# Causal mask of an attention second pass: a minimum on DVE in PSUM in place of mask products on PE

## What was changed

In the second pass the mask products are gone and the first score product opens the accumulation. When a group's scores are in its two banks, DVE takes the minimum of the four diagonal blocks (2 banks x 2 blocks x 128 columns) with a tile `keep` that holds -1e30 where the mask is and 3e38 elsewhere, in place in PSUM; ACT's exponential waits for that (`kept`) and no longer for the score products (`sT_ps`). On PE the scores of the second group no longer come after both groups' mask products, but after its own wait. `keep` is one more load of 64 KB at the start of layer 1. The first pass keeps its mask products.

```diff
+        keep = sb("keep", [P, P])
...
-        sT_ps, exp_ready = S("sT_ps", HP), S("exp_ready", HP)
+        sT_ps, exp_ready, kept = S("sT_ps", HP), S("exp_ready", HP), S("kept", HP)
...
-            for t, s in ((ident[:], "ident"), (work[:, 0:P], "mask"), (cs[:], "cs"), (b12[:], "b12")):
+            for t, s in ((ident[:], "ident"), (work[:, 0:P], "mask"), (keep[:], "keep"), (cs[:], "cs"), (b12[:], "b12")):
...
                 elif step == "weigh":
                     for g in (2 * i, 2 * i + 1):
-                        wait(act, sT_ps, b, g + 1)
+                        wait(act, kept, b, g + 1)
                         if g == 0 and not last(b):
                             wait(act, rpl_ready, b + 1, KT)
...
+                elif step == "weigh":
+                    for g in (2 * i, 2 * i + 1):
+                        wait(dve, sT_ps, b, g + 1)
+                        s = bank[:, 2 * (g % 2):2 * (g % 2) + 2].rearrange("p r (c n) -> p r c n", c=2)[:, :, :, 0:P]
+                        dve.tensor_tensor(s, s, keep[:].unsqueeze(1).unsqueeze(1).broadcast_to([P, 2, 2, P]), ALU.min
+                                          ).then_inc(kept.sem, 1)
                 elif step == "divide":
                     wait(dve, pv_done, b, 2 * i + 2)
...
                     else:
                         before(pe, fh_ready, b, 2 * (g + 1))
                     for r in range(2):
-                        diagonal(o(g, r), maskb, identb)
-                for g in pairs:
-                    for r in range(2):
-                        pe.matmul(o(g, r)[:, 0:T], Ks[ps(r), g, 0:P], Qs[ps(r), g, 0:T], start=False, stop=False,
+                        pe.matmul(o(g, r)[:, 0:T], Ks[ps(r), g, 0:P], Qs[ps(r), g, 0:T], start=True, stop=False,
                                   skip_group_check=True)
                     for r in range(2):
                         ins = pe.matmul(o(g, r)[:, T:3 * P], Ks[ps(r), g, P:T], Qs[ps(r), g, P:T],
...
+        "keep": f(np.where(mask < 0, np.float32(-1e30), np.float32(3e38)).T),
```

More of the change, by code:

```diff
@@ L1157, in _ @@
         def _(act):
-            act.wait_ge(const_in.sem, 64)
+            act.wait_ge(const_in.sem, 80)
             act.copy(identb[:], ident[:]).then_inc(set_up.sem, 1)
@@ L1249, in _ @@
         def _(dve):
-            dve.wait_ge(const_in.sem, 64)
+            dve.wait_ge(const_in.sem, 80)
             for row in (32, 96):
```

## What the kernel has to compute

```python
q, k, v = (proj(wq), proj(wk), proj(wv))       # (B, 32, T, 16), T = 256
q = _apply_rope(q, sin, cos)
k = _apply_rope(k, sin, cos)
scores = jnp.einsum('bnth,bnsh->bnts', q, k) * (1.0 / math.sqrt(h))
causal = jnp.tril(jnp.ones((T, T), dtype=bool))
scores = jnp.where(causal, scores, -jnp.inf)
attn = jax.nn.softmax(scores, axis=-1)
out = jnp.einsum('bnts,bnsh->bnth', attn, v)
...
x = x + ga * _L1_attn_ref(h, L1_attn_wq, L1_attn_wk, L1_attn_wv, L1_attn_wo)
h = _layernorm(x, axis=-1) * (1 + cb) + sb
x = x + gb * _L1_ffn_ref(h, L1_ffn_w12, L1_ffn_b12, L1_ffn_w3, L1_ffn_b3)
```

## The kernel as it stood

| | |
|---|---|
| median of 3 runs | 1708.79 us (1708.37 to 1710.09) |
| profiled execution, its own time | 1716.29 us |
| its span in the trace | 1714.5 us |
| PE busy | 1370.4 us (80%) |
| DVE busy | 1156.5 us (67%) |
| ACT busy | 669.7 us (39%) |
| POOL busy | 361.1 us (21%) |
| mask products of both passes, L1378 | 512 of 282 / 273 ns each (overlapping) |
| exponential L1223, 128x768 from PSUM | 128 of 808 ns |
| normalisation L1267, 128x512 | 538 ns, two in a row |
| layer 1 in the span | from about 1047 us to the end |

### Its profile

The page is one execution under the profiler, slowest core; times in us unless marked ns, Lnnn a source line. Parts: engine busy times, 40 slices in busy tenths (PEclk is TensorE's granted clock), DMA queues, the critical chain, the costliest instruction groups (busy, mean ns, idle before and its releaser), DMA issues. The chain is left out here.

```text
span 1714.5 us, 23835 instructions
## 1 busy us (share of the span) xinstructions
PE 1370.4 (80%) x9154; PEld 1023.5 (60%) x9154; DVE 1156.5 (67%) x1100; ACT 669.7 (39%) x1321; POOL 361.1 (21%) x351
## 2 busy tenths in 40 slices
PE   5627588887989797978892268999999999998896
PEld 1115476676767575756671245677777777676665
DVE  4559999999999999998734425646464646453432
ACT  2256354555555464634321304242424242424141
POOL 0002120404040402111002111323232323232112
PEclk9758799899989899999995668999999999999797
DMA  9431111111121121210004644343434352525110
GB/s 377 143 124 50 62 69 62 63 73 38 50 92 50 61 81 61 81 49 32 1 19 151 145 64 119 70 114 73 109 70 113 66 114 65 117 51 119 26 40 19
DMA packets 62025, 140.77 MB, mean 82 GB/s; under 512 B 14417, under 2 KB 32337, under 8 KB 53777
## 3 DMA queue, kind: packets, MB, share of 16 engines
q1 hardware_dynamic: 61968, 140.00, 28.5%
HBM read 113.76 MB, written 25.69 MB: 81 GB/s over the span
## 5 line engine op out<-in xcount | busy, mean ns | idle before, releaser
L670 DVE TENSOR_TENSOR_SCAN l_w<-l_dA,l_w 128x2048 f32<-128x2048 f32 x64 | 282.5, 4414 | 1.3 <-ACT l_dA L524 0.4
L727 PE MATMUL ys<-l_w,l_ident 128*128 128x256 f32 x1024 | 251.4, 402 | 38.0 <-DVE l_w L676 38.0
L727 PEld LDWEIGHTS ys<-l_w,l_ident 128*128 128x128 f32 x1024 | 206.1, 203 | 89.1 <-DVE l_w L676 43.2
L524 ACT ACTIVATE l_dA<-l_dt,l_A 128x255 f32<-128x255 f32 x512 | 210.5, 500 | 46.5 <-DVE l_dt L657 44.8
L743 PE MATMUL gu<-l_h2h,w 128*128 128x256 f32 (+1 forms) x704 | 190.2, 308 | 13.5 <-POOL l_h2l L504 6.9
L743 PE MATMUL gu<-l_h2l,w 128*128 128x256 f32 (+1 forms) x704 | 174.0, 285 | 0.0
L753 PE MATMUL op<-w,l_hh 128*128 128x512 f32 (+1 forms) x352 | 170.6, 614 | 0.0
L1304 DVE TENSOR_REDUCE l_nm<-l_bank 128x6 f32<-128x768 f32 x128 | 118.1, 952 | 75.2 <-PE l_bank L1399 74.8
L488 POOL TENSOR_TENSOR l_mr<-l_mv,l_minus_one 128x2 f32<-128x2 f32 x16 | 34.9, 2182 | 623.3 <-DVE l_mv L625 622.5
L743 PEld LDWEIGHTS gu<-l_h2h,w 128*128 128x128 f32 (+1 forms) x704 | 134.0, 190 | 27.1 <-issue 10.4
L676 DVE TENSOR_TENSOR l_w<-l_w,l_Cb 128x2048 f32<-128x2048 f32 x64 | 148.2, 2315 | 0.0
(11 more groups left out here) (190 smaller groups left out, 2705.9 us busy)
## 6 DMA issues: line engine op xcount, KB each, us to landing
l_Bb<-s_bc SPq DMA_DIRECT2D x16, 1024.0 KB, 4.6
l_Cb<-s_bc SPq DMA_DIRECT2D x16, 1024.0 KB, 6.8
wm<-in_wmod SPq DMA_DIRECT2D x6, 2048.0 KB, 13.5
l_Qs<-s_qk SPq DMA_DIRECT2D x96, 128.0 KB, 5.0
l_Ks<-s_qk SPq DMA_DIRECT2D x96, 128.0 KB, 7.0
raw<-in_w SPq DMA_DIRECT2D x8, 1024.0 KB, 13.0
s_qk<-l_rph SPq DMA_DIRECT2D x32, 256.0 KB, 2.2
s_qk<-l_rpl SPq DMA_DIRECT2D x32, 256.0 KB, 2.5
```

The lines of the kernel that those rows point to most:

```text
L524: ins = act.activation(dA[:, s, n, 1:T], dt[:, k, 1:T], ACT.Exp, scale=A[:, k, h * NH + n:h * NH + n + 1])
L670: dve.tensor_tensor_scan(ws, dA[:, i % DR].rearrange("p n t -> p (n t)"), ws, 0.0, ALU.mult, ALU.add).then_inc(scanned.sem, 1)
L727: ins = pe.matmul(ys[:, k], ident[:], w[:, s, n], start=False, stop=(h == HALF - 1 and k % 2 == 1 and n == NH - 1), skip_group_check=True)
```

## On the chip

The kernel now needs 1.5% more time.

| | before | changed |
|---|---|---|
| median | 1709.44 us (1708.37 to 1717.17, 4 runs) | 1736.57 us (1735.09 to 1738.67, 4 runs) |
| span of the profiled execution | 1714.5 us | 1733.3 us |
| PE busy | 1370.4 us | 1352.1 us |
| DVE busy | 1156.5 us | 1237.1 us |

The ratio is 1.0153, 95% interval 1.0137 to 1.0169: about 27 us slower.

What follows compares the result with a forecast made beforehand. PE was taken to bound the second pass, with minima then delayed in DVE's order: about +5.9 us per element, 47 for eight, less about 5, gives +42 us. Forecast 1750 us, slower, range 1725 to 1772.

Steps and rivals of the forecast that it cites:

- PE sets the pace of the second pass: Second pass before the change: PE takes 2.59 us per unit of two head groups, 0.54 us of it mask products.
- The minimum takes 0.69 us: Each of two added minima per unit on DVE, for 512 elements, estimated between 0.42 us for 256 and 1.22 for 1024.
- Most of the PE gain is lost to latency: Second pass: minima stand between scores and exponential with no running ahead, so a bare unit only falls from 2.59 to about 2.5 us.
- DVE's order: Second pass: minima queue behind output (+1.2 us), statistics and reciprocal with product (+2.6), normalisation and another such pair (+2.1).
- 5.9 us for each of eight elements: Second pass: net loss per element, 47 us for eight, less about 5 as the last lack statistics or normalisation: +42 us.
- The last values wait 0.6 us longer: End of an element's second pass: last values wait about 0.6 us longer; the first unit and one bare unit give 0.6 back.
- The other side: Second pass: PE's queue absorbs the waits, the full removal shows, kernel ends near 1675 us; chance of any faster result 0.07.

## Afterwards

### Why the prediction was right in direction and in range, and too high by 13 us

The main cause of the measured outcome: each minimum (694 ns) stands on DVE between a group's scores and its exponential, in banks that PE can't refill before that exponential, and three times per element it stands behind 2.4 to 3.6 us of other DVE work. The second pass of a middle element went from 18.63 to 22.36 us, and over eight elements the passes grew by 28.1 us in the profiled executions; everything else there became shorter, so that their spans differ by 18.8 us, while the median grew by 27. With the mask products put back beside the minima the kernel took 1753.6 us against 1711.9 us for the kernel before, so the minima alone cost about 42 us and the removed products, beside them, give back 17.

- *PE sets the pace of the second pass, 2.59 us per unit, the mask products 0.54 us of it.* Right. With the whole mask of that pass left out, its length fell from 18.63 to 15.37 us, 0.47 us for each of seven steps.
- *The minimum takes 0.69 us.* Right: 694 ns. The Trainium skill, "VectorE: DVE Perf Modes", in the section on the TRN2 errata gives (N + 151) / 0.96 ns for a float32 `tensor_tensor` add, 691 ns for 512. The trace agrees, for a minimum in PSUM.
- *Most of the PE gain is lost to latency: the bare unit (two groups of heads; bare where no other DVE work stands ahead of its minima) only falls from 2.59 to 2.5 us.* Right for the one such step that the forecast counted by itself: from unit 2 to 3 (units and elements are counted from 0) it is 2.51 us at full clock. But the way there was another. The forecast let both groups of a unit start together and queue at DVE and then at ACT. In the trace the groups are 0.7 us apart, and PE itself fills that step but for 0.26 us: scores of both groups, then the values of the unit before, then at once the next scores:

```profile
1229.74 0.39 PE L1422 MATMUL l_bank<-l_Qs,l_Ks 50*128 50x256 f32 x2 [1.15 <-ACT l_work L1224]
1230.44 0.39 PE L1422 MATMUL l_bank<-l_Qs,l_Ks 50*128 50x256 f32 x2 [0.26 <-ACT l_work L1224]
1230.81 0.64 PE L1444 MATMUL l_pv<-l_work,l_V 128*32 128x256 f32 x8
1232.25 0.39 PE L1422 MATMUL l_bank<-l_Qs,l_Ks 50*128 50x256 f32 x2
```

  In the step that follows a queued unit PE has done those values during the wait, and what is left is the loop of one pair of banks: scores to minimum 0.49 us, minimum to exponential 0.81, exponential to next scores 0.86 (in the changed kernel scores start at 1239.24, minimum at 1239.73, exponential at 1240.54; an exponential at 1238.38 is followed by scores at 1239.24), together 2.16. There are three such steps per element.
- *DVE's order is the larger term.* Right as a mechanism in a middle element, too high in size, and this is the largest part of the 13 us. Forecast were +1.2, +2.6 and +2.1 us for the pairs of steps with the output, with statistics and divide, with normalisation and divide. Measured: (4.20 + 2.16) - (2.66 + 3.04) = +0.66, (4.83 + 2.16) - (2.58 + 2.59) = +1.82, (4.34 + 2.16) - (2.59 + 2.58) = +1.33 us. The step behind each queued unit, 0.34 us shorter than a bare unit of 2.5, makes up 1.0 of the 2.1 us missing per element; the rest stays open. Minima cut to 0.17 us but left in the same place still made the pass 19.73 us against 15.37 without any: of the 6.99 us that full minima add, 4.36 are the queue, 2.63 the duration. Over all eight elements the two are about equal, 28.2 and 26.7 us. With statistics and normalisation moved out, the two long steps fell from 4.83 and 4.34 to 3.32 and 3.42 us, and the passes by 18.1 us in all, while the same move did nothing for the time of the kernel before (1711.46 against 1711.67 us). The last two elements of the changed kernel, which have neither statistics nor normalisation, show the same 3.32 and 3.42 us without any move.
- *5.9 us for each of eight elements, less 5 for the last ones.* Too high also in the count. The first element has no output of an earlier element on DVE beside it, and its pass grew by 1.9 us, not 5.9; the passes of the last two grew by 1.2 and 1.9 us, where the forecast left about 3.4 each. The five between grew by 3.7 to 5.5 us, the clock below included.
- *The last values wait 0.6 us longer.* Not seen: the stretches between passes did not grow (461.5 to 456.1 us in all, 5.3 of the difference in a single stretch, ahead of the last element, where the kernel before waits 1.43 us for keys and goes on at a granted clock of 0.56, and the changed kernel does neither).
- *A term left out: the clock.* In some elements the granted clock fell inside the pass, in which PE now waits 1 to 2.3 us at a time; in others, with the same waits, it did not. Two windows of the changed kernel over units 1 to 3, of element 2 and of element 3:

```profile
1228.00:1233.00 5.00, 3.59 (x71) 2.43 (x64) 3.10 (x6) 3.02 (x4) 0.00 (x0) 1.00 0.74 234
1317.00:1322.00 5.00, 3.59 (x46) 2.05 (x40) 2.38 (x4) 3.02 (x4) 0.00 (x0) 0.74 0.83 250
```

  The column behind the counts of POOL is the granted clock: 1.00 of 2.4 GHz, and 0.74 on average. The step into unit 3 took 2.51 us in the first and 4.01 in the second. In the same window of the other elements the clock is 0.73 to 0.86 in five, whose step took 2.88 to 3.73 us, and 1.00 in one, with 2.51 us. Above 2.51 us these steps sum to about 5 us over elements 1, 3, 4, 5 and 7, an estimate of what the clock added to the passes; so the forecast, which has no such term, owes part of its closeness to it. With statistics and normalisation moved out the step stayed at 2.51 or 2.52 us in elements 1 to 6 but took 4.04 us in the last one, at 0.72; what decides on the fall was not tested.
- *The other side: the full removal shows, 1675 us.* It did not come even without minima: with no mask at all in the pass the kernel took 1707.52 us against 1711.67, a ratio of 0.9984 (0.9962 to 1.0005). The passes were 26.8 us shorter and the stretches between them 26.3 us longer. The loads of the next element's stacked queries and keys may start only when the pass has used the old ones, and from their start to the scores that use them it takes 15 us with or without the mask (15.1 and 15.7 ahead of element 3), so a shorter pass exposes them: PE waited 24.5 us in all for them, at most 4.92 at a time, where the kernel before waits 5.1 and at most 1.81. After the longest wait it ran at the 1.2 GHz level. With these loads cut by 29% the kernel without the mask took 1688.51 us. The Trainium skill, "TensorE: Matmul & The Clock Gate", section "What's actually happening", says that "the default state is throttled, and activity releases the throttle"; the trace agrees, with a granted clock of 1.00 before this wait and 0.50 behind it.

The times carry a spread: the kernel before gave single runs between 1706.4 and 1721.6 us, and the profiled executions of two kernels may differ by some us outside the pass. The lengths of the pass repeat to within 0.1 us over the middle elements wherever the clock stays at 1.00 (in the changed kernel only element 2 of them is free of it, and its steps are the ones given above), so the shares above are taken from them and not from differences of medians.

### What to carry to other kernels

Before a step is moved from the busy engine to an idle one, look at what the new engine does in program order just ahead of it: an engine with a third of its time free still holds back a producer and consumer that share two buffers whenever a 2 to 4 us block lies between. Price a chain that goes round through a few buffers by the loop of one buffer, and beside it by all that the producer does between two fills; the longer of the two sets the step, and it can change from one step to the next. And before counting time saved on the busiest engine, ask which load is released at the end of the stage: if it was only just hidden, the saving turns into a wait for it.

### What the runs showed of the hardware

A pause can cost PE more than its length. In the kernel without a mask in the second pass, behind the 4.92 us wait for the keys, products of 512 columns started 0.42 us apart (1247.52, 1247.94) at granted clock 0.50, where they start 0.23 us apart at 1.00 (1253.24 to 1253.47 in the same timeline). The same work, from the first mask product behind the wait to the third pair of them, took 7.81 us there (1243.55 to 1251.36, at 0.50) and 4.40 us in the kernel before (1243.84 to 1248.24, at 1.00). These 3.4 us and the 3.1 us of longer waiting (4.92 against 1.81) account for the 6.4 us by which that stretch grew: the next pass began 73.38 us behind the last unit's first exponential, in the kernel before 66.97. The length of the pause alone did not decide: in the kernel before the clock stayed at 1.00 behind the wait of 1.81 us and was 0.56 behind one of 1.43 us, ahead of the last element.
